# One whole-width cast of w2, at step 9 of an expert's first layer, and GpSimd's two stores ahead of the w2 subtraction

## What was changed

Before, ScalarE casts w2 to its high part in four pieces of 128x512, one at each of the steps 0 to 3 of the first layer, and GpSimd subtracts when all four are there. After, it casts all 128x2048 in one instruction at step 9, behind `hidden_high` of step 8. The semaphore counts one for each expert instead of four. On GpSimd the two stores of the previous expert's last tiles (k = 2 and 3), which stood behind the w2 subtraction, now stand ahead of it. TensorE's, VectorE's and the queue's instructions are the same.

```diff
--- before.py
+++ after.py
@@ -1708,12 +1708,11 @@
                             hidden_high(e, q - 1)
                         if e > 0 and q in (2, 4, 6, 8):
                             gated(e - 1, HT + q // 2 - 1)
-                        if q < FT // 2:
+                        if q == 9:
                             act.wait_ge(w2_in, 16 * e + 16)
                             if e > 0:
                                 act.wait_ge(z_mm, e * G)
-                            two = slice(2 * q, 2 * q + 2)
-                            nc.scalar.copy(w2_high[:, two, :], w2[:, two, :]).then_inc(w2h_ok, 1)
+                            nc.scalar.copy(w2_high[:, :, :], w2[:, :, :]).then_inc(w2h_ok, 1)
                     hidden_high(e, Q - 1)
                     if not last:
                         act.wait_ge(w1_in, 16 * e + 32)
@@ -1800,11 +1799,11 @@
                 g.wait_ge(w1h_ok, 1)
                 first_low()
                 for e in range(NX):
-                    g.wait_ge(w2h_ok, FT // 2 * (e + 1))
-                    g.tensor_tensor(w2_low[:, :, :], w2[:, :, :], w2_high[:, :, :].bitcast(F32), ALU.subtract).then_inc(w2l_ok, 1)
                     if e > 0:
                         store(e - 1, 2)
                         store(e - 1, 3)
+                    g.wait_ge(w2h_ok, e + 1)
+                    g.tensor_tensor(w2_low[:, :, :], w2[:, :, :], w2_high[:, :, :].bitcast(F32), ALU.subtract).then_inc(w2l_ok, 1)
                     if e < NX - 1:
                         g.wait_ge(w1h_ok, e + 2)
                         first_low()
```

## The program it belongs to

```python
edge_index = jnp.stack([src, dst])
xn = _layernorm(x, axis=-1)
x = x + _L0_gnn_ref(xn, edge_index, edge_attr_64, ...) + _L0_mix_ref(xn[None], L0_mix_Wqkv, L0_mix_Wout, L0_mix_gamma)[0]
x = x + _L0_ffn_ref(_layernorm(x, axis=-1)[None], L0_ffn_gate_w, L0_ffn_gate_b, L0_ffn_w1, L0_ffn_b1, L0_ffn_w2, L0_ffn_b2)[0]

def _L0_ffn_ref(h, gate_w, gate_b, w1, b1, w2, b2):
    ...
    C = max(1, math.ceil(CAPACITY_FACTOR * T / E))
    probs = jax.nn.softmax(logits, axis=-1)
    idx = jnp.argmax(probs, axis=-1)
    prb = jnp.take_along_axis(probs, idx[:, None], axis=1)[:, 0]
    ...
    buf = jnp.zeros((E, C, D), dtype=h.dtype).at[idx, pos_safe].set(x, mode='drop')
    hmid = jax.nn.relu(jnp.einsum('ecd,edf->ecf', buf, w1) + b1[:, None, :])
    ybuf = jnp.einsum('ecf,efd->ecd', hmid, w2) + b2[:, None, :]
    pos_g = jnp.minimum(pos, C - 1)
    y_tok = ybuf[idx, pos_g] * (prb * kept)[:, None]
    y = y_tok.reshape(B, L, D)
    y = jnp.nan_to_num(y, nan=0.0, posinf=10000.0, neginf=-10000.0)
    return y
```

## Baseline

| | before |
|---|---|
| time, median of 3 runs | 3484.17 us (3481.26 to 3487.82) |
| time of the profiled execution | 3484.17 us |
| its span | 3482.5 us |
| mean granted TensorE clock | 0.836 |
| TensorE matmuls busy | 2434.9 us (70%) |
| VectorE busy | 2172.1 us (62%) |
| GpSimd busy | 1924.0 us (55%) |
| ScalarE busy | 1269.5 us (36%) |

### Profiler output for the unedited kernel

One profiled execution on the slowest core, in us unless ns is written; L12 is line 12 of the kernel. 1 busy time (PEld: TensorE's weight loads), 2 busy tenths in 40 slices (PEclk: granted clock), 3 DMA queues, 4 the chain that ended last, 5 costly groups with the idle time before them and its releaser, 6 DMA issues. The chain is left out here.

```text
span 3482.5 us, 57630 instructions
## 1 busy us (share of the span) xinstructions
PE 2434.9 (70%) x13175; PEld 1779.1 (51%) x13176; DVE 2172.1 (62%) x5049; ACT 1269.5 (36%) x3239; POOL 1924.0 (55%) x1968
## 2 busy tenths in 40 slices
PE   2017767667335447999999999999799970888880
PEld 1003333333224326777777777777544470777770
DVE  8984444444203337888888888888556653555654
ACT  1002111111224323454544545445356520655540
POOL 0037777777776777777777777777500006222215
PEclk7558878878556658999999999999899955999995
DMA  9614444444334534444444444444844422222215
GB/s 354 219 31 148 132 137 133 136 134 131 92 83 127 144 116 108 131 128 132 128 131 131 129 132 128 132 132 128 88 125 131 120 92 92 79 67 88 80 34 153
DMA packets 404084, 429.77 MB, mean 123 GB/s; under 512 B 155786, under 2 KB 324534, under 8 KB 403016
## 3 DMA queue, kind: packets, MB, share of 16 engines
q1 hardware_dynamic: 324887, 259.44, 24.2%
q0 software_dynamic: 79152, 169.80, 18.3%
HBM read 288.79 MB, written 147.67 MB: 125 GB/s over the span
## 5 line engine op out<-in xcount | busy, mean ns | idle before, releaser
L949 POOL DMA_INDIRECT qg<-q_tab,eb x928 | 902.5, 972 | 311.5 <-issue 214.2
L474 POOL DMA_INDIRECT sorted_d<-ea,slot_i x830 | 803.9, 969 | 271.7 <-issue 236.3
L1032 ACT ACTIVATE r_high<-hq 128x256 fp32r<-128x256 f32 x464 | 194.0, 418 | 607.0 <-DVE hq L1086 607.0
L1086 DVE TENSOR_TENSOR hq<-bank,qg 128x512 f32<-128x512 f32 x464 | 319.6, 689 | 151.7 <-DMA qg<-q_tab,eb 88.2
L978 PE MATMUL bank<-big_p,ohT 128*128 x1856 | 366.3, 279 | 0.0
L975 PE MATMUL bank<-w1c_high,eaT 128*128 128x256 f32 x928 | 340.0, 366 | 0.0
L964 PE MATMUL bank<-ident_r,onehots 128*128 128x128 f32 x928 | 263.3, 351 | 65.0 <-DVE onehots L1072 42.5
L464 DVE COPY ea<-dst_i 128x10 int32 (+1 forms) x83 | 14.8, 178 | 440.5 <-DMA sorted_d<-ea,slot_i 429.6
L991 PE MATMUL bank<-r_full,onehots 128*128 128x257 f32 x928 | 279.0, 382 | 0.0
L605 PE MATMUL bank<-ident,xn 128*128 128x128 f32 x100 | 27.3, 427 | 340.8 <-DVE xn L774 340.8
L976 PE MATMUL bank<-w1c_low,eaT 128*128 128x256 f32 x928 | 260.3, 281 | 0.0
(11 more groups left out here) (291 smaller groups left out, 6021.7 us busy)
## 6 DMA issues: line engine op xcount, KB each, us to landing
sorted_d<-big_s SPq DMA_DIRECT2D x116, 264.0 KB
eb<-sorted_d SPq DMA_DIRECT2D x116, 264.0 KB
ea<-in_edge_attr SPq DMA_DIRECT2D x83, 320.0 KB, 3.8
gh_d<-gh SPq DMA_DIRECT2D x50, 384.0 KB
ght<-gh_d SPq DMA_DIRECT2D x50, 384.0 KB, 3.1
incoming<-in_L_ffn_w SPq DMA_DIRECT2D x16, 1024.0 KB, 5.2
qg<-q_tab,eb POOLq DMA_INDIRECT x928
sorted_d<-ea,slot_i POOLq DMA_INDIRECT x830
```

Source lines behind the costliest of these rows:

```text
L474: g.indirect_dma_start(out=s.sorted_d, out_offset=OFF(ap=slot_i[:, h, j:j + 1], axis=0), in_=ea[:, h, j, :], in_offset=None).then_inc(scat ...
L949: g.indirect_dma_start(out=qg[:, q, j, :], out_offset=None, in_=s.q_tab, in_offset=OFF(ap=eb[:, c, n % LOAD, j, ED:ED + 1].bitcast(I32), a ...
L1086: v.tensor_tensor(hq[:, n % 4, :, :].rearrange("p j f -> p (j f)"), s.bank[2 + b][:, :], qg[:, q, :, :].rearrange("p j f -> p (j f)"), ALU ...
```

## Expected

TensorE bounds an expert (about 55 us), its second layer waiting on GpSimd's w2 subtraction. Six middle experts at +14 us (84), first +6, last +7: +97 us, 3581, with allowance 3578 us, range 3545 to 3600.

## Timing with the edit

Change in run time: +2.7%.

The changed kernel takes 3577.76 us (median of 4 runs, 3574.55 to 3578.34); the kernel before, run beside it, 3483.39 us. The ratio is 1.0267, 95% interval 1.0249 to 1.0285: 94 us slower. The profiled execution took 3575.86 us.

The account below looks back on a forecast made before the run.

Parts of the forecast that it names:

- That the second layer hangs on GpSimd's subtraction of w2 by two waits: Each expert's second layer opens after w2's low part and the next expert's tokens; both hang on GpSimd's w2 subtraction.
- When the subtraction ends: Fourth expert: VectorE's step 10 clean-up ends at 3147.0, then stores 1.1 us, subtraction 4.6 us; w2's low part ready near 3153.
- 14.7 was forecast: Fourth expert: the second layer opens near 3161.4 instead of near 3146.7, 14.7 us late.
- How long w1 and tokens take together: Loads behind the w2 subtraction: 8.4 us, as ahead of the first expert, from issue at 2945.5 to transposes at 2953.9.
- What is given back and what the clock takes: Middle experts: less VectorE backlog gives back some 2 us; the clock after the pause takes about 1 us.
- The clock's term: TensorE's clock after the pause ahead of the second layer: takes about 1 us in each middle expert.
- The sum: All eight experts: six middle ones 84 us, first +6, last +7; +97 us, 3581 us, with some allowance 3578.
- 14 each (84): Six middle experts: +14 us each, 84 us, from the late second layer, less backlog and the clock.
- the allowance that took 3581 down to 3578 us: Whole kernel: some allowance for steps that arrive earlier, from 3581 to 3578 us.
- its 6 us: First expert: no stores for the subtraction to wait for, so only +6 us.
- The strongest way to the other side: All eight experts: early subtraction's 2.2 us idle and low clock vanish, about 4 us each saved, 3452 us; faster 0.03.

## Review

### Why the prediction was right, and where its terms were off

The main cause of the 94 us: the w2 subtraction on GpSimd now ends 32.4 us after an expert's first layer starts, where it ended at 13.1, and two things that TensorE needs for the second layer hang on it. w2's low part comes 8 us after TensorE is done with the first layer, and the next expert's tokens, which share a queue with w1 behind the same wait, another 8 us later. TensorE stands idle for about 16.5 us in each of the six middle experts (the second to the seventh), and the new waits in front of the second layer sum to 116.8 us.

Each half of the change delays the subtraction by itself, and in the changed kernel the stores' place is the one that counts, save in the first expert, which has no stores to wait for. The kernel before with only the two stores moved ahead took 3572.1 us (ratio 1.0254, nearly the whole loss); the changed kernel with the stores put back, where only the cast is late, took 3523.6 us (1.0113, some 43 us); both together give 1.0267. The two effects don't add, since GpSimd starts at the later of two times, and the stores' wait for VectorE's clean-up (26.5 us after the start) is later than the cast (19.6).

Point by point:

- **That the second layer hangs on GpSimd's subtraction of w2 by two waits, for w2's low part and then for the tokens.** It holds. With the tokens alone issued ahead of the wait the kernel took 3523.6 us, and TensorE waited 8.4 us for w2's low part in each of seven experts.
- **When the subtraction ends.** Forecast: VectorE's clean-up of the previous outputs, for which the stores wait, done 27.7 us after the first layer's start, the subtraction at 33.7. Measured: 26.5 and 32.4. TensorE's first layer went faster, 23.3 us instead of 26.8, as VectorE no longer stops in it: with the stores alone moved ahead and the four early casts kept it took 23.4 us too. This is hidden, since TensorE waits in any case. The second layer opened 13.1 us later after the start than before (40.5 against 27.4), where 14.7 was forecast.
- **How long w1 and tokens take together.** Forecast from their load ahead of the first expert, 8.4 us; measured 8.2 (3186.13 to 3194.30). A duration of the same pair of transfers from elsewhere in the trace was a good price. In the changed kernel with the stores put back the pair took 9.8 us in the fourth expert, so the price isn't fixed.
- **What is given back and what the clock takes.** Forecast: 2 us back from a smaller VectorE backlog, 1 us lost to the clock after the pause. The clock's term was too small. The second layer starts at a granted clock of 0.50 (1.2 GHz) after the pause; in the first expert it grew from 24.0 to 26.6 us, in the last from 21.3 to 22.9. In the fourth expert TensorE's waits for the tokens' low parts fell from 3.1 to 0.7 us, 2.4 back, and the second layer still took 26.8 us instead of 26.5; the difference, about 2.7 us, is put down to the clock. The page "TensorE: Matmul & The Clock Gate" of the Trainium skill (Part 1: The HAM clock gate, What's actually happening) lists 1.2 GHz as the idle state and 2.4 GHz as the busy one; the stretches of this trace agree (1.00 before the pause, 0.50 in it, 1.00 again 8 us after it).
- **The sum.** The middle six cost 76.8 us, 12.8 each, where 14 each (84) was forecast; the first cost 9.7, not 6; the last 6.7, not 7. The errors nearly cancel, and the allowance that took 3581 down to 3578 us came from no row: that the forecast lies within 1 us of 3577.76 is luck; the mechanism is not. In the first expert the second layer opened 7.2 us later, counted from the first layer's start, and then ran 2.6 us longer at the slow clock; the second of these was missing in its 6 us. About 2 us of its 9.7 seem to be the execution's and not the change's: the granted clock was 0.56 in the first 4 us of that execution's first layer, and with the same instructions, in the run with the stores put back, the expert took 57.8 us instead of 59.7.
- **The strongest way to the other side**, that the early stop of VectorE under the subtraction goes away and about 4 us an expert are saved: the saving is real, and it is spent in the pause. In the kernel before TensorE stood idle for 2.21 us behind that stop and then ran 5.6 us at a mean granted clock of 0.78; without it the first layer is 3.5 us shorter. With the stores put back and the tokens issued ahead, so that neither wait is large, the last expert took 46.2 us instead of 48.7, but the whole kernel 3501.3 us, 20 us over the kernel before: VectorE's stop falls late there, and TensorE's waits in the second layer for the tokens' low parts grew from 20.3 to 44.5 us in all. That the stop alone makes these waits is argued from the order in the trace; the width of the cast and the tokens' new place were not tested apart.

### What to carry to other kernels

Before moving an instruction on an engine with slack, list who waits for it and what those in turn release: here GpSimd was busy 55% of the time, and one subtraction on it freed a buffer, behind which a queue held an unrelated load. GpSimd's subtraction began only after the latest wait of everything ahead of it in its program, so a store that waits for another engine's late step is dear when it stands in front of anything on the path: two stores moved ahead cost 91 us here with no instruction added. Where TensorE waits for "issue", look at the loads that its wait names in the code; moving one load tells which it was.

### What the runs showed of the hardware

VectorE's subtraction of two SBUF tiles stands still while GpSimd subtracts: two of 128x512 took 4.70 us in the kernel before, one alone takes 0.69. The line of the kernel before, beside GpSimd's subtraction from 3127.79 to 3132.38:

```profile
3128.84 4.70 DVE L1750 TENSOR_TENSOR hT_low<-hid,hT_high 128x512 fp32r<-128x512 f32 x2 [0.93 <-ACT hT_high L1677]
```

The price of the stop depends on its place. In the first half of the first layer it costs 3.5 us of TensorE's time an expert; beside steps 9 to 11, in the run with the stores put back and the tokens issued ahead, it left the first layer at 23.3 us, and the second took 5.8 us more (32.3 against 26.5); how much of that is the stop's own, no run shows. The other way round, with the stores put back, GpSimd's subtraction began 0.6 us before two of VectorE's had ended and took 5.07 us; in the changed kernel, where it began alone, it took 4.51. The page "SBUF — State Buffer" of the Trainium skill (SBUF: two separate sides) calls the port pair that the two engines share "an **exclusive lock**, not a bandwidth split"; the trace agrees: VectorE's two instructions, each 0.69 us alone, began at 3128.8 and ended at 3133.5, 1.2 us behind GpSimd's end at 3132.4.
